# One-activation norms and softplus, and other start points for the bulk weight loads, in a transformer block on eight cores

**Profile.** One profiled execution on the slowest core, in us unless ns is written; L12 is line 12 of the kernel. 1 busy time (PEld: TensorE's weight loads), 2 busy tenths in 40 slices (PEclk: granted clock), 3 DMA queues, 4 the chain that ended last, 5 costly groups with the idle time before them and its releaser, 6 DMA issues.

```text
span 440.4 us, 12897 instructions; the slowest of 8 cores (431.7 to 440.4 us)
## 1 busy us (share of the span) xinstructions
PE 346.7 (79%) x5710; PEld 294.7 (67%) x5710; DVE 241.0 (55%) x490; ACT 190.0 (43%) x382; POOL 103.1 (23%) x137
## 2 busy tenths in 40 slices
PE   4999889359877887867988869734789778797777
PEld 4888767247656776656976659633678567686677
DVE  2363646665995379786379973842541335312411
ACT  3713466935725345644167552300122496413521
POOL 0104012222236232154142371431431000000100
PEclk9999699567978698996899987955569999999959
DMA  8990001573000306000220001182000120000000
GB/s 204 303 318 11 1 1 49 97 237 146 5 3 4 98 2 241 3 5 10 61 77 4 4 2 49 51 236 102 5 2 0 42 102 1 1 0 1 0 1 12
DMA packets 7487, 27.47 MB, mean 62 GB/s; under 512 B 2524, under 2 KB 3720, under 8 KB 6024
## 3 DMA queue, kind: packets, MB, share of 16 engines
q1 hardware_dynamic: 7432, 26.66, 19.4%
HBM read 26.48 MB, written 0.18 MB: 61 GB/s over the span
## 4 chain that ended last, share of the span: by engine, by line
PE 58%; DVE 17%; ACT 10%; issue 8%; DMA 4%; SPq 2%; DVEq 0%; ACTq 0%
PE psA L1866 5%; DVE arena L1199 5%; PE psA L1545 5%; DVE arena L1101 4%; DMA arena<-ent_wT_dram 4%; PE psB L1479 4%; PE psA L1552 3%; PE psA L1641 3%; PE psB L1853 2%; PE psB L1663 2%; PE psB L1671 2%; PE psB L1399 2%; PE psB L1688 2%; PE psB L1721 2%; PE psB L1406 2%
## 5 line engine op out<-in xcount | busy, mean ns | idle before, releaser
L495 POOL TENSOR_TENSOR arena<-arena 128x512 f32<-128x512 f32 (+1 forms) x28 | 33.0, 1180 | 123.9 <-PE psB L1663 103.6
L1199 DVE TENSOR_TENSOR arena<-arena 128x512 f32<-128x512 f32 (+1 forms) x56 | 55.2, 998 | 0.1
L1101 DVE SCALAR_TENSOR_TENSOR arena<-psA,par,arena 128x255 f32<-128x255 f32 (+2 forms) x120 | 47.8, 471 | 3.1 <-ACT arena L649 3.1
L1545 PE MATMUL psA<-hT,slots 128*128 128x256 f32 x160 | 40.9, 404 | 1.7 <-issue 1.7
L1545 PEld LDWEIGHTS psA<-hT,slots 128*128 128x128 f32 x160 | 30.5, 199 | 5.8 <-issue 1.5
L768 ACT ACTIVATE arena<-psB 128x128 f32<-128x128 f32 (+2 forms) x24 | 8.4, 349 | 50.3 <-PE psB L1688 42.8
L1688 PEld LDWEIGHTS psB<-arena 32*32 32x32 f32 x1024 | 12.0, 118 | 19.0 <-issue 18.0
L1688 PE MATMUL psB<-arena 32*32 32x16 f32 x1024 | 13.8, 189 | 13.8 <-DVE arena L1224 7.4
L1176 DVE COPY_PREDICATED arena<-mask_n,psB 128x256 f32<-128x256 int32 x20 | 11.0, 552 | 23.1 <-PE psB L1663 23.1
L649 ACT ACTIVATE arena<-psA,par 128x256 f32<-128x256 f32 x40 | 16.5, 468 | 16.1 <-PE psA L1545 16.0
L1704 PEld LDWEIGHTS psB<-arena 32*32 32x32 f32 x1024 | 12.8, 123 | 15.3 <-issue 15.0
(11 more groups left out here) (242 smaller groups left out, 779.2 us busy)
## 6 DMA issues: line engine op xcount, KB each, us to landing
slots<-head_w_dram SPq DMA_DIRECT2D x4, 2048.0 KB, 13.4
arena<-ent_pw_dram SPq DMA_DIRECT2D x2, 1024.0 KB, 11.1
arena<-ent_wT_dram SPq DMA_DIRECT2D x2, 1024.0 KB, 14.2
arena<-k_rows SPq DMA_DIRECT2D x4, 512.0 KB, 4.6
wo_slot<-wo_dram SPq DMA_DIRECT2D x4, 512.0 KB, 5.5
slots<-w_gu_dram SPq DMA_DIRECT2D x1, 2048.0 KB, 13.8
arena<-o_rows SPq DMA_DIRECT2D x3, 512.0 KB, 6.0
arena<-w_at_dram SPq DMA_DIRECT2D x1, 1280.0 KB, 5.6
```

Source lines behind the costliest of these rows:

```text
L495: nc.gpsimd.tensor_tensor(ks, ks, dsel.broadcast_to(list(ks.shape)), ALU.mult).then_inc(ks_done, 1)
L1101: ins = nc.vector.scalar_tensor_tensor(y[:, shift:], src[:, 0:T - shift], w, y[:, shift:], ALU.mult, ALU.add)
L1199: nc.vector.tensor_tensor(kp, kp, dm.broadcast_to(list(kp.shape)), ALU.mult).then_inc(upd_done, 1)
L1545: last = mm(of_head(dst, g), slot[:, off + DH * k:off + DH * k + DH], hT[:, k, :], start=(k == 0), stop=(k == KT - 1))
```

**Old kernel.**

| | before |
|---|---|
| time, median of 3 | 445.99 us (443.56 to 446.01) |
| the profiled execution | 442.36 us; its slowest core's span 440.4 us |
| cores | 431.7 to 440.4 us |
| PE busy | 346.7 us (79%) |
| DVE busy | 241.0 us (55%) |
| ACT busy | 190.0 us (43%) |
| ffn0 first, KDA, the rest | 0 to 56, 56 to 350, 350 to 440 us, roughly |

**Task.**

```python
x = x + 0.5 * ffn0(layernorm(x))   # tanh/sin gates, then 4 layers: matmul, LayerNorm
x = x + kda(layernorm(x))          # 16 heads of 128, see below
x = x + 0.5 * ffn0(layernorm(x))
x = x + 0.5 * ffn1(layernorm(x))   # silu(gate) * up, inner width 1024
x = x + gated_scan(layernorm(x))   # with an RMSNorm inside
x = x + 0.5 * ffn1(layernorm(x))

# kda, per head:
q = l2norm(silu(conv4(x @ Wq))) * D ** -0.5;  k = l2norm(silu(conv4(x @ Wk)));  v = silu(conv4(x @ Wv))
g = -exp(A_log) * softplus(x @ Wfa @ Wfb + dt_bias);  beta = sigmoid(x @ Wb)
S = S * exp(g);  u = (v - k @ S) * beta;  S = S + outer(k, u);  o = q @ S     # token by token
out = (rmsnorm(o, w) * sigmoid(x @ Wga @ Wgb)) @ Wo
```

**Change tried.**

- Every LayerNorm and RMSNorm root, and the output norm of KDA's last step, is one activation, `Abs_reciprocal_sqrt`, where it was a Ln and an Exp, under another table. The key norms and the output norms of KDA's other steps keep Ln and Exp.
- Softplus is one activation, with its own table loaded before it and the table of logarithms after it; VectorE's `front_softplus` goes, and with it two of the derived columns of `par`.
- On SyncE, the head weights of step s+1 are loaded once the last projection of step s has run; the output norm's rows of step s-2 and `wo` of step s-1 now wait for the same point. `w_gu` and `w_dn` wait until the last output matmul of KDA, where they waited for projections of the last steps.

```diff
@@ block.sync
             def front_weights(s):
-                if s >= 2:
-                    sp_eng.wait_ge(proj_done, 5 * (s - 1))
                 sp_eng.dma_start(slots[:, s % 2, :]..., d["head_w"][:, G * s:G * s + G, :]).then_inc(s_slot, 16)
...
             for s in range(1, STEPS):
+                sp_eng.wait_ge(proj_done, 5 * (s + 1))
                 if s > 1:
                     norm_of_output(s - 2)
+                    out_loads(s - 1)
                 if s + 1 < STEPS:
-                    sp_eng.wait_ge(s_slot, 16 * (s + 1))
                     front_weights(s + 1)
                 beta_of_keys(s)
-                out_loads(s)
+            sp_eng.wait_ge(lev_done, LEVELS * (STEPS - 1) + 3)
             norm_of_output(STEPS - 2)
-            sp_eng.wait_ge(proj_done, 5 * (STEPS - 1))
+            out_loads(STEPS - 1)
+            sp_eng.wait_ge(o_done, STEPS)
             load(w_gu, "w_gu", s_wff)
-            sp_eng.wait_ge(proj_done, 5 * STEPS)
             load(w_dn, "w_dn", s_wff)
@@ block.scalar
+            def roots():
+                act.preload_act_table_set("abs_reciprocal_sqrt_and_small")
+            def softs():
+                act.preload_act_table_set("softplus")
...
                 act.wait_ge(var_done, u + 1)
-                nc.scalar.activation(rstd[:, tok[half]], var[half], ACT.Ln, scale=scale, bias=eps).then_inc(ln_step, 1)
-                act.wait_ge(ln_step, u + 1)
-                nc.scalar.activation(rstd[:, tok[half]], rstd[:, tok[half]], ACT.Exp, scale=-0.5).then_inc(rstd_done, 1)
+                nc.scalar.activation(rstd[:, tok[half]], var[half], ACT.Abs_reciprocal_sqrt, scale=scale, bias=eps
+                                     ).then_inc(rstd_done, 1)
...
             def ffn0_act(r):
-                logs()
+                if r == 0:
+                    roots()
                 norm(N_PRE[r])
                 silus()
...
-                logs()
+                roots()
                 for layer in range(LAYERS):
...
             def softplus(s):
                 act.wait_ge(proj_done, proj_count(s, 3))
+                softs()
                 for g in range(G):
-                    last = nc.scalar.activation(of_head(sp, g), of_head(proj_ps(s, 3), g), ACT.Abs,
+                    last = nc.scalar.activation(of_head(sp, g), of_head(proj_ps(s, 3), g), ACT.Softplus,
                                                 bias=par[:, head(s, g), PAR_B:PAR_B + 1])
-                last.then_inc(sp_step, 1)
-                act.wait_ge(sp_step, 3 * s + 1)
-                nc.scalar.activation(sp, sp, ACT.Exp, scale=-1.0).then_inc(sp_step, 1)
-                act.wait_ge(sp_step, 3 * s + 2)
-                nc.scalar.activation(sp, sp, ACT.Ln, bias=c_one).then_inc(sp_step, 1)
+                last.then_inc(sp_done, 1)
+                logs()
...
             for s in range(1, STEPS + 1):
                 if s > 1:
                     finish_norm(s - 2)
+                if s == STEPS:
+                    roots()
...
             for half, t in enumerate(halves):
                 act.wait_ge(sso_done, STEPS + half)
-                nc.scalar.activation(so[:, t], pairs[1][:, t], ACT.Ln, scale=1.0 / DH, bias=c_o_eps).then_inc(lno_done, 1)
-                act.wait_ge(lno_done, STEPS + half)
-                nc.scalar.activation(so[:, t], so[:, t], ACT.Exp, scale=-0.5).then_inc(ro_done, 1)
+                nc.scalar.activation(so[:, t], pairs[1][:, t], ACT.Abs_reciprocal_sqrt, scale=1.0 / DH, bias=c_o_eps
+                                     ).then_inc(ro_done, 1)
@@ block.vector
-            def front_softplus(s):
-                dve.wait_ge(sp_step, 3 * s + 3)
-                for g in range(G):
-                    last = nc.vector.scalar_tensor_tensor(of_head(sp, g), of_head(proj_ps(s, 3), g),
-                                                          par[:, head(s, g), PAR_NEG_B:PAR_NEG_B + 1], of_head(sp, g),
-                                                          ALU.max, ALU.add)
-                last.then_inc(sp_done, 1)
```

More of the change, by code:

```diff
@@ L43 @@
 OFF_Q, OFF_K, OFF_V, OFF_FB, OFF_GB, HEAD_COLS = 0, 256, 512, 768, 896, 1024
-PAR_B, PAR_NEG_B, PAR_NEG_A, PAR_NEG_AB, PAR_COLS = 12, 13, 14, 15, 16
+PAR_B, PAR_NEG_A, PAR_COLS = 12, 13, 14
 N_PRE = (0, 6)
@@ L261, in macaron_program @@
         w4_done, bias_mm, bias_done = sem("w4_scaled"), sem("bias_mm"), sem("bias_done")
-        cen_done, sq_done, var_done, ln_step, rstd_done, hT_done = (
-            sem("centred_mm"), sem("centred_sq"), sem("var_mm"), sem("var_ln"), sem("rstd_done"), sem("hT_done"))
+        cen_done, sq_done, var_done, rstd_done, hT_done = (
+            sem("centred_mm"), sem("centred_sq"), sem("var_mm"), sem("rstd_done"), sem("hT_done"))
         ap_done, tanh_done, sin_done, sin_sq, coef_done, h_done = (
@@ L277, in macaron_program @@
         s_row_k, s_row_o, s_so = sem("k_rows_stored"), sem("o_rows_stored"), sem("o_norm_loaded")
-        th_done, sp_step, sp_done, a_done, ksd_done, br_mm = (
-            sem("th_done"), sem("sp_step"), sem("sp_done"), sem("a_done"), sem("keys_decayed"), sem("beta_r_mm"))
+        th_done, sp_done, a_done, ksd_done, br_mm = (
+            sem("th_done"), sem("sp_done"), sem("a_done"), sem("keys_decayed"), sem("beta_r_mm"))
         br_out = sem("beta_r_out")
@@ L448, in _ @@
                 nc.gpsimd.tensor_tensor(dst, dst, ident[:, :], ALU.add).then_inc(pool_step, 1)
-            pool.wait_ge(par_exp, 1)
+            pool.wait_ge(s_wk, 48)
             link(nc.gpsimd.tensor_copy(par[:, :, 0:13], par_raw[:, :, 0:13]))
-            link(nc.gpsimd.tensor_scalar(par[:, :, PAR_NEG_B], par_raw[:, :, 12], -1.0, None, ALU.mult))
-            link(nc.gpsimd.tensor_scalar(par[:, :, PAR_NEG_A], par_raw[:, :, 13], -1.0, None, ALU.mult))
-            link(nc.gpsimd.tensor_tensor(par[:, :, PAR_NEG_AB], par[:, :, PAR_NEG_A], par_raw[:, :, 12], ALU.mult))
             link(nc.gpsimd.tensor_scalar(o_w[:, :], o_w[:, :], 0.5, None, ALU.mult))
@@ L531, in back_reset @@
                 nc.gpsimd.tensor_copy(Xc[:, :, :], ident_all).then_inc(x_reset, 1)
+            pool.wait_ge(par_exp, 1)
+            link(nc.gpsimd.tensor_scalar(par[:, :, PAR_NEG_A], par_raw[:, :, 13], -1.0, None, ALU.mult))
             front_late(0)
@@ L637, in _ @@
             ffn0_act(0)
-            act.wait_ge(s_wk, 48)
-            nc.scalar.activation(par_raw[:, :, 13], par_raw[:, :, 13], ACT.Exp).then_inc(par_exp, 1)
             norm(N_KDA)
@@ L742, in front_late @@
                     last = nc.scalar.activation(of_head(D[0], g), of_head(sp, g), ACT.Exp,
-                                                scale=par[:, head(s, g), PAR_NEG_A:PAR_NEG_A + 1],
-                                                bias=par[:, head(s, g), PAR_NEG_AB:PAR_NEG_AB + 1])
+                                                scale=par[:, head(s, g), PAR_NEG_A:PAR_NEG_A + 1])
                 last.then_inc(a_done, 1)
@@ L812, in finish_norm @@
                 nc.scalar.activation(o_norm, o_norm, ACT.Exp, scale=-0.5).then_inc(ro_done, 1)
-            act.wait_ge(par_step, 4)
+            act.wait_ge(par_step, 2)
             tap(0, 0, kc)
@@ L824, in _ @@
             logs()
+            nc.scalar.activation(par_raw[:, :, 13], par_raw[:, :, 13], ACT.Exp).then_inc(par_exp, 1)
             sum_copy(0, 0, sum_k)
@@ L828, in _ @@
             tap(0, 2, vc)
+            act.wait_ge(par_step, 3)
             front_late(0)
@@ L883, in _ @@
             for half in range(2):
-                last = nc.scalar.activation(rstd_ln[:, tok[half]], var[half], ACT.Ln, scale=1.0 / HID, bias=c_ln_eps)
+                last = nc.scalar.activation(rstd_ln[:, tok[half]], var[half], ACT.Abs_reciprocal_sqrt, scale=1.0 / HID,
+                                            bias=c_ln_eps)
             last.then_inc(res_rstd, 1)
-            act.wait_ge(res_rstd, 1)
-            nc.scalar.activation(rstd_ln[:, :], rstd_ln[:, :], ACT.Exp, scale=-0.5).then_inc(res_rstd, 1)
             silus()
@@ L1258, in finish_sum @@
                                         ).then_inc(xadd_done, 1)
-            dve.wait_ge(par_step, 4)
+            dve.wait_ge(par_step, 2)
             dve.wait_ge(s_masks, 64)
@@ L1268, in _ @@
             front_rows(0)
-            front_softplus(0)
             for half in range(2):
@@ L1281, in _ @@
                             front_values(0)
-                    if l == 1 and s < STEPS:
-                        front_softplus(s)
                     if s < STEPS:
@@ L1348, in _ @@
             nc.vector.copy_predicated(h_own[:, :, :], own, hT[:, :, tok[1]]).then_inc(own_done, 1)
-            dve.wait_ge(res_rstd, 2)
+            dve.wait_ge(res_rstd, 1)
             for half in range(2):
```

**After the run.** The kernel now needs 1.1% less time.

The kernel after the change takes 438.92 us (median of 4 runs, 437.27 to 442.71) where the one before took 446.0 us beside it. The ratio is 0.989, with a 95% interval of 0.984 to 0.994: 1.1% faster, about 5 us by the ratio, where 11.5 us were forecast. The time lies inside the forecast range, the size of the gain doesn't. Some executions take longer at a lower granted clock on one half of the chip; the ratios leave them out, so they are not quotients of the medians beside them.

The account below looks back on a forecast made before the run. Bound by TensorE and VectorE alternating in KDA's tiny matmuls and masked copies, and by the norms' chain from centre to scale. 446.0 less 8.0 (loads) and 3.6 (norms), softplus a wash, is 434.4; it said 434.5, between 427 and 443 us.

Parts of the forecast that it names:

- 3.6 us for this: LayerNorm, RMSNorm and output norm roots: losing an Exp gives 3 us in six other norms and 0.6 in the last output norm.
- the four layers of each ffn0 gain almost nothing: Norms in each ffn0: the shorter root buys almost nothing, as VectorE's y_ff pass has just ended when it starts scaling.
- 7 us back from the pauses of TensorE in KDA's last step: KDA's last step: pauses of 4.48 and 4.00 us, read as bulk load starving TensorE of instructions; moving it returns 7 us.
- The 2 us from the head weights moved past the levels less 1 that reappears: KDA steps: head weights loaded behind the levels give back 2 us, minus 1 us that reappears.
- Softplus as a wash: Softplus in each KDA step: Exp 1.06 and Ln 1.15 us replaced by two 1.28 us table loads; taps start no earlier.
- The way to the other side: KDA steps 1 and 2: k_rows queue behind head weights; 461 us if exposed in both, 448 for half; slower given 0.07.

**Why the prediction was wrong.**

**What made the kernel faster: mainly the norms, 3.5 of the 5 us.** One root activation for a Ln and an Exp takes an Exp of 309 ns out of each of 27 roots and 0.63 us twice out of KDA's last output norm. With the norms alone changed, the stages behind KDA take 97.9 us for 101.1 and the norm ahead of KDA 4.2 for 4.5: 3.5 us. The forecast had 3.6 us for this, and was right in most of its parts too. It said that the four layers of each ffn0 gain almost nothing since VectorE is still in another pass when the root is ready; after the change the root is ready at 361.43 and VectorE free at 361.83. The gain is in the norms that stand by themselves: last output norm 0.7 us, second ffn0 0.5, first ffn1 0.3, last ffn1 0.5. The gated scan went from 17.2 to 16.0 us, but only 0.4 of that is the shorter root: two cores of before take 16.4 us for it at a granted clock of 0.99 and more, and the other 0.8 us is the clock of 0.92 to 0.94 that the other six had there. The forecast had no term for the clock, so part of its agreement on the sum is luck.

**The step that failed: 7 us back from the pauses of TensorE in KDA's last step, since the bulk load of w_gu and w_dn moves behind KDA.** Measured, the last step gave back 0.4 us. The reading of the pauses was right in kind, though the stretch holds 128x32 matmuls beside the 32x16 ones. They are TensorE waiting for instructions: on all eight cores after the change the pause is as long as the distance between two 16 KB instruction packets, less 2.3 to 2.8 us. The Trainium skill, "Runtime: NRT & Kernel Launch", section "Instruction fetch mechanics", says that an engine's instructions are refilled in blocks of 16 KiB, 256 instructions, by a DMA queue of its own, and calls the cost mostly hidden. The 16 KB agree with this trace; hidden it is not here, where a pause reached 6.8 us.

What the forecast missed is in the same diff. The change takes w_gu and w_dn (3 MB) out of the last step but puts the output norm's rows and wo (1 MB) at level 3 of its seven, among the densest small matmuls. All eight cores then have one pause of 3.6 to 6.8 us there in place of two that summed to 4.4 to 8.5, and the last step is 57.2 us for 57.6. The pause ends when the loads do: the late packet starts once 90% or more of the 1 MB has moved. The forecast treated these small loads only as something that might come late, and never asked what they would hold up. With that one wait moved from level 3 to level 6 the long pause is gone on all eight cores, the last step takes 53.2 us, and the kernel 434.8 us, ratio 0.975 to before. The term would then have been about 4 us, not 7; pauses of 1.1 to 2.1 us stay at the same matmuls with no load in flight.

**The 2 us from the head weights moved past the levels less 1 that reappears.** Not seen in a run: with only the loads moved, steps 1 and 2 of KDA have a mean of 124.3 us together for 123.2 before. The loads alone gave 2.7 us by the ratio (0.994), of which 1.8 us is in the last step, and nothing on the median core (436.2 us for 435.9).

**Softplus as a wash.** The forecast was that ScalarE gains nothing and that VectorE's four passes were off the path, since the convolution waits for ScalarE's taps. Small in size, but the second half is wrong. With softplus alone changed the kernel took 1.6 us less (0.996, interval 0.993 to 1.000). On ScalarE two activations of 1.06 and 1.15 us went, two table loads of 1.28 us came, and the first tap starts 4.18 us behind the start of softplus where it was 3.74. But VectorE's passes stood ahead of the convolution on its own engine and held it 0.88 us beyond the end of the second tap. Without them it starts 5.05 us behind the start of softplus for 5.45, in each of four steps. The Trainium skill, "ScalarE: Activation LUTs", section "What ACT_TABLE_LOAD costs", gives 1283 ns for a load and a further drain, 2.66 us for a switch. The load agrees; of the drain this case shows nothing: a load starts at 227.15 and its Softplus at 228.45, the Softplus ends at 230.02 and the next load starts at 230.03. By the page's figure the two switches would have been about 5.3 us a step, an estimate, and softplus slower.

**The way to the other side: row loads queued behind 2 MB of head weights, 448 or 461 us.** It didn't happen. The key rows still land in 4.5 us (4.6 before), and KDA's steps 1 and 2 take 122.8 us for 123.2.

**Why 5 us and not 3.5.** The terms seen in stages, 3.5 us of norms and 0.4 us of last step, leave about 1 us, which is within the interval and no more than softplus gave alone. The parts measured singly multiply to 0.974 (0.983 for the norms, 0.994 for the loads, 0.996 for softplus), the whole is 0.989. They don't add, and why is not settled. The span of the median core, averaged over the executions that the ratios use, gives another view than the slowest core: 435.9 us before, 432.6 after, 429.1 with the norms alone, 432.6 with softplus alone, 425.9 with the wait at level 6. By it norms and softplus alone give 6.8 and 3.3 us, which is about the 10.0 us of the kernel with the wait at level 6 and three times the 3.3 us of the kernel after; with two to six executions each, which differ among themselves by up to 5 us, and with a before that stands beside the single parts and not beside the kernel after, this is a hint and not a proof. One part of the scatter shows in the traces: the first 40 us or so of KDA's step 3, up to its key transposes, take 40 us on some cores and 44 on others, whatever the kernel. On most of the long ones an instruction packet starts about 14 us into the stretch and not 11, with no load in flight, TensorE pauses for 1.7 to 2.3 us, and the granted clock is at 0.5 (1.2 GHz) for 3.4 us behind the pause. Short stretches were on 3 of 8 cores before and after, and on 6 of 8 with the norms alone.

The clock also spoiled the one profiled execution of after. In the first ffn1, on cores 0 and 5 (us, busy us of each engine with counts, PEclk, DMA share, GB/s):

```profile
369.00:400.00 31.00, 28.02 (x148) 24.27 (x148) 6.96 (x15) 8.37 (x16) 0.00 (x0) 1.00 0.00 1
```

```profile
369.00:400.00 31.00, 29.18 (x120) 24.60 (x120) 5.07 (x10) 6.59 (x11) 0.00 (x0) 0.81 0.00 1
```

Core 5, at a mean clock of 0.81, needs 31.0 us for the stage that core 0, at 1.00, does in 26.0. Cores 4 and 5 are at the lower clock and end last; the other six end at 428.8 to 435.6 us, which is why the span of 440.7 us is no longer than that of before by anything the change did.

**What to carry to other kernels.**

A pause on TensorE without a releaser, in a stretch of hundreds of tiny matmuls, can be an instruction packet held up by data loads, and 1 MB placed there held TensorE up nearly as long as 3 MB had (3.6 to 6.8 us in one pause, 4.4 to 8.5 in two). So when a load is moved, ask of every load in the new order, the small ones too, which stretch it now runs in: one wait moved from level 3 to level 6 brought 4 us of the last step, more than all the other load moves. An activation taken out of a norm pays its own length only where the next engine is idle at that moment; in the ffn0 layers VectorE was busy for 0.4 us beyond the end of the shortened root. And when passes leave an engine, look at what stands behind them on that same engine: the convolution waited for VectorE's own softplus passes 0.88 us longer than for ScalarE's taps.

**What was not expected of the hardware.**

- Instructions travel as DMA packets of 16 KB that the trace shows, one each 3.5 to 5 us in the dense levels. When one is late TensorE stops 4.6 to 5.0 us after the start of the packet before it, and goes on 2.2 to 2.4 us after the start of the late one (all eight cores after the change).
- 1 MB of loads holds back the instruction packet that falls due in it until 90% or more of the 1 MB has moved (24 cores, three kernels). Begun 0.5 to 1.2 us behind a packet it delayed the next by under 1 us; begun 2.2 to 3.5 us behind one, by 2 to 6 us.
- A step may take 40 or 44 us on neighbouring cores of one execution, by when a packet comes and a stretch of 3.4 us at half clock behind it.
- With the old norms 29 of the 32 cores in four profiles ran either the second ffn0 at a granted clock of 0.94 or the gated scan at 0.90 to 0.94, which cost them 0.6 to 1.1 us. With the norms alone changed all eight ran the ffn0 at 1.00 and seven the scan at 0.99 or more. Why is not shown.
